# Masking the last group of attention scores on DVE instead of on ACT and POOL

### Which function is being tuned?

```
q, k, v = heads of layernorm(x) @ W_Q, ctx @ W_K, ctx @ W_V     # q, k rotated (xpos)
sim = einsum('bhnd,bhsd->bhns', q, k) * decay_mask               # 0 above the diagonal
ret = einsum('bhns,bhsd->bhnd', sim, v)
ret = group_norm(ret) * silu(query @ g_w.T + g_b)
x   = x + tanh(g_xattn) * (ret @ out_w.T + out_b)
h   = layernorm(x);  top 2 of softmax(h @ Wg)
x   = x + tanh(g_ffn) * (gelu(h @ W1) @ W2 + sum_top2 w_e * gelu(h @ Wu_e) @ Wd_e)
```

### What does the change do?

DVE multiplies the fourth group by the triangle as it does the other three, straight from bX to `sim`. ACT's copy, POOL's multiply and their two semaphores are gone. Whoever waited for the copy or for POOL's product now waits for DVE's count of masks, four a tile instead of three.

```
 # POOL
-                    t = tile_of(SCORE)
-                    if t is not None:
-                        pool.wait_ge(copied, t.at(1, 1))
-                        nc.gpsimd.tensor_tensor(sim[:, 12:16, :], sim[:, 12:16, :],
-                                                const("tri").unsqueeze(1).to_broadcast([P, 4, P]), ALU.mult
-                                                ).then_inc(masked_p, 1)
 # ACT, between the square and xn
-                    t = tile_of(SCORE)
-                    if t is not None:
-                        act.wait_ge(scored, t.at(2, 2))
-                        wait(act, pvt, t.at(1))
-                        nc.scalar.activation(sim[:, 12:16, :], bX, ACT.Copy).then_inc(copied, 1)
 # DVE, mask_round(t, r)
-                    if r == 0:
-                        vec.tensor_tensor(sim[:, 4:8, :], bX, tri.to_broadcast([P, 4, P]), ALU.mult
-                                          ).then_inc(masked, 1)
+                    vec.tensor_tensor(sim[:, 8 * r + 4:8 * r + 8, :], bX, tri.to_broadcast([P, 4, P]), ALU.mult
+                                      ).then_inc(masked, 1)
 # PE, score_round(t, r)
-                    wait(pe, masked, t.at(3, 2 * r))
-                    wait(pe, copied, t.at(1))
+                    wait(pe, masked, t.at(4, 2 * r))
 # PE, PROJ, before the transposes into bT
-                        wait(pe, copied, t.at(1, -2))
+                        wait(pe, masked, t.at(4, -8))
 # PE, SCORE, before the transposes of q and k
-                        wait(pe, copied, w.at(1))
+                        wait(pe, masked, w.at(4))
 # PE, PV, round r
-                            pe.wait_ge(masked, p.at(3, 2 + r))
-                            if r:
-                                pe.wait_ge(masked_p, p.at(1, 1))
+                            pe.wait_ge(masked, p.at(4, 2 + 2 * r))
```

More of the change, by code:

```diff
@@ L264, in build @@
             qs_done, pvh, pvt, rt_out = sem("qs_done"), sem("pvh"), sem("pvt"), sem("rt_out")
-            copied, masked_p = sem("copied"), sem("masked_p")
             stated, sm_done = sem("stated"), sem("sm_done")
```

### What did one profiled run look like?

How to read it: one execution, slowest core, us unless ns; L and a number is a source line. 1 busy time by engine, 2 the same in 40 slices (tenths; PEclk the granted TensorE clock), 3 DMA queues, 4 the chain that set the end, 5 groups by cost and what they waited for, 6 DMA issues and landing times. The chain is left out here.

```text
span 672.2 us, 21643 instructions
## 1 busy us (share of the span) xinstructions
PE 607.2 (90%) x6754; PEld 485.4 (72%) x6755; DVE 441.0 (66%) x1627; ACT 376.9 (56%) x928; POOL 426.9 (64%) x427
## 2 busy tenths in 40 slices
PE   1788999999999999998699499999999999999993
PEld 1567877787777778777589389977777777777772
DVE  5556888888888888888777466654444444444440
ACT  4555664455455445544445175656666766666662
POOL 4578899998989999999974100003565555555554
PEclk9999999999999999999999889999999999999997
DMA  7232211211111111110111297236799778778774
GB/s 266 63 120 65 65 48 51 64 48 47 63 55 50 52 63 47 47 40 26 39 35 50 73 303 242 85 104 111 131 141 137 133 128 132 132 130 130 129 119 57
DMA packets 82373, 64.22 MB, mean 96 GB/s; under 512 B 44402, under 2 KB 74994, under 8 KB 81908
## 3 DMA queue, kind: packets, MB, share of 16 engines
q1 hardware_dynamic: 69012, 45.57, 25.8%
q0 software_dynamic: 13296, 17.83, 16.2%
HBM read 32.04 MB, written 24.02 MB: 83 GB/s over the span
## 5 line engine op out<-in xcount | busy, mean ns | idle before, releaser
L1218 POOL DMA_INDIRECT out<-yb,xg x71 | 111.6, 1572 | 144.8 <-ACT yb L1267 126.8
L416 POOL TENSOR_TENSOR pout<-pin,pexp 128x2 f32<-128x2 f32 x78 | 124.0, 1601 | 23.7 <-DVE pin L746 23.0
L1484 PE MATMUL yD<-WFH,hs 128*128 (+1 forms) x728 | 134.1, 273 | 0.9 <-DVE hs L1351 0.9
L1484 PE MATMUL yD<-WFL,hs 128*128 (+1 forms) x364 | 99.2, 273 | 0.0
L1452 PE MATMUL uA<-WFH,xgs 128*128 x284 | 96.1, 379 | 1.1 <-DVE WFL L1370 1.1
L465 POOL DMA_INDIRECT rows_by_expert<-xn,posi x64 | 65.0, 1016 | 22.4 <-issue 14.9
L1484 PEld LDWEIGHTS yD<-WFH,hs 128*128 128x128 f16 x728 | 71.2, 98 | 8.8 <-issue 1.5
L1335 DVE TENSOR_TENSOR hk<-g,hk 128x256 f16<-128x256 f32 x71 | 30.2, 426 | 60.7 <-ACT hk L1233 60.7
L1351 DVE TENSOR_TENSOR hs<-hT,hs 128x256 f16<-128x256 f32 x71 | 30.2, 425 | 51.8 <-ACT hs L1254 51.8
L1247 ACT ACTIVATE g<-uA 128x512 f32<-128x512 f32 x71 | 42.4, 597 | 35.6 <-PE uA L1452 35.2
L543 ACT ACTIVATE rT<-bR 128x256 f32<-128x256 f32 x32 | 12.3, 384 | 86.1 <-PE bR L984 86.1
(11 more groups left out here) (199 smaller groups left out, 1809.7 us busy)
## 6 DMA issues: line engine op xcount, KB each, us to landing
xg<-rows_by_expert SPq DMA_DIRECT2D x71, 130.0 KB, 2.3
stage<-wf_in SPq DMA_DIRECT2D x36, 256.0 KB, 4.1
X<-x_in SPq DMA_DIRECT2D x32, 128.0 KB, 2.1
ctxb<-ctx_in SPq DMA_DIRECT2D x32, 128.0 KB, 2.1
out<-X SPq DMA_DIRECT2D x32, 128.0 KB, 2.8
hs<-hk SPq DMA_TRANSPOSE x71
out<-yb,xg POOLq DMA_INDIRECT x71, 4.2
rows_by_expert<-pad_in SPq DMA_DIRECT2D x8, 130.0 KB, 3.1
```

What stands on the lines that cost most here:

```text
L416: nc.gpsimd.tensor_tensor(pout[:, m.slot(2), a:b], pin[:, m.slot(2), a:b], pexp[:, a:b], ALU.pow).then_inc(done, 1)
L1218: pool.indirect_dma_start(out_d[:, :], bass.IndirectOffsetOnAxis(ap=xg[:, j % RX, TK:TK + 1].bitcast(I32), axis=0), yb[:, j % YB, :], None ...
L1484: z = mm(yD[p.slot(2)][:, :], st, mo, start=k == 0 and q_ == 0, stop=k == FC - 1 and q_ == 2)
```

### How long did it take before?

| | before |
|---|---|
| median of 3 runs | 673.64 us |
| the profiled execution's own time | 673.96 us |
| its span in the profile | 672.2 us |
| granted TensorE clock, mean of the span | 0.987 |
| PE busy in the span | 607.2 us (90%) |
| DVE busy | 441.0 us (66%) |
| POOL busy | 426.9 us (64%) |
| ACT busy | 376.9 us (56%) |
| POOL's multiply of the fourth group | 41.0 us, 32 times, 1280 ns each |
| DVE's masks from bSS | 44.3 us, 64 times, 691 ns each |

### What was predicted before the run?

The prediction took a DVE and PE ring to bound the first stage: 0.61 us of mask less 0.42 us slack gives 0.19, taken as 0.22 us over some 30 steps, +6.5 us, hence 680 us, range 673 to 687.

### What happened to the run time?

Change in run time: +1.4%.

The changed kernel takes 682.95 us, median of 4 runs (681.43 to 685.92), against 673.88 us before (4 runs): a ratio of 1.0135, 95% interval 1.0096 to 1.0174. It is 9.1 us slower. The profiled execution of it took 685.92 us, its span is 684.1 us.

The account below looks back on a forecast made before the run.

Parts of the forecast that it names:

- The slack: First stage, DVE: X's wait for PE's output product, 8.4 us in 20 times, absorbs 0.42 us of each step.
- the 0.61 us: First stage, DVE's program: one added 512-wide mask, passed on in full to the split of the transposed inputs.
- one price for all steps: First stage: each of some 30 steps grows by 0.22 us, giving +6.5 us.
- POOL's release gives nothing: First stage: no engine waits for POOL, so taking 1.28 us from it releases nobody.
- ACT's release gives almost nothing: First stage: removing ACT's 0.62 us copy ahead of xn gains little; PE's transposes then wait for DVE's last mask.
- strongest way to a faster kernel: First stage: ACT's xn and POOL hold the ring, steps start 0.15 us sooner; 669 us; faster by over 0.5%: chance 0.12.
- The release of bX through DVE: First stage: PE's transposes wait for DVE's last mask, adding a little to the 0.19 us where it delays them.
- the ring: Rest of each first-stage step: DVE and PE alternate through top-2 selection, PE's ranking and the masks, absorbing nothing.

Follow-up runs that it names:

- second trace of the changed kernel: The changed kernel run again with nothing further altered, to get another trace and a partner for the other runs; 683.45 us, ratio 1.0131 against the kernel before.
- first trace of the changed kernel: The profiled execution of the changed kernel from its original measurement against the kernel before; that execution took 685.92 us, the median of its runs was 682.95 us.

### Why was the prediction right, and where its sum was off?

The change was forecast to make the kernel slower, 680 us with a range of 673 to 687; it was measured at 682.95 us, a ratio of 1.0135 (1.0096 to 1.0174).

**The main cause is one more mask of 0.60 us in DVE's program, which is on the path of the step.** It was forecast, and it is shown: with the mask from bSS of the second round done twice and nothing else changed, ACT's copy and POOL's product kept, the kernel took 681.48 us, 7.2 us more than the 674.3 us before it on the same chip. The changed kernel took 683.45 us there.

**The slack was read right.** The prediction set off 0.42 us, X's wait for PE's output product, against the 0.61 us, and expected a step longer by 0.19 to 0.22 us. In the trace after, that wait is gone, and the steps of the loop went from 9.83 to 9.98 us, 0.15 us each. With the doubled mask alone they went to 10.00 us: 0.17 us paid, 0.43 us absorbed.

**The term of the sum that was mis-sized is one price for all steps.** The prediction took some 30 steps at 0.22 us and wrote 6.5 us (the product is 6.6). By the second trace of the changed kernel the 20 loop steps cost 3.0 us in all, 0.15 us each, while the 8 steps ahead of them cost 2.9 us, 0.37 us each, and the end of the first stage 1.6 us: 7.5 us. That 6.5 came so close is in part luck, a loop priced too high against an entry priced too low. The early steps pay for what the prediction took as free, the release of POOL and ACT beside a longer program of DVE: the doubled mask with copy and product kept costs 1.1 us in these 8 steps; the doubled mask with the fourth group neither copied nor masked costs 2.4 us. In the two steps that make 1.1 of the 1.3 us between them, an instruction of DVE is held up by POOL (last section); that this is the cause was not tried by itself. The profiled execution was longer by another 0.7 us ahead of the masks and 1.6 us in the expert stage. The first lies within the spread of the traces, and 1.4 us of the second are absent in the other trace of the same changed kernel. So about 7.5 us of the 9.2 are traced to the first stage, and the rest stays open.

**That POOL's release gives nothing was right for the time as a whole.** POOL was 91% busy (182.55 us of 200), and no wait named it. With its product taken away alone, the kernel took 674.25 us, a ratio of 1.0014 (0.9996 to 1.0033).

**That ACT's release gives almost nothing was wrong by itself, and right in company, but not for the reason given.** The prediction said PE's transposes wait for xn behind the copy only "now and then", and would wait for DVE's last mask instead. With copy and mask both gone the kernel took 669.75 us, 4.5 us less than before: the waits of these transposes, 5.4 us in 20 steps, were gone with them. Most of that stood in the list as "issue", with no releaser named. With DVE's program lengthened by the doubled mask, the kernel without copy and mask took 680.19 us (before it: 673.7), hardly better than with the copy (681.48; before it: 674.3), although its transposes wait for no mask at all. So what swallows the relief is DVE's longer program, not the wait for the mask. The prediction's strongest way to a faster kernel had its first half right (669 us was the price of the relief alone) and its second wrong: the mask does not vanish in DVE's idle time, 26 us in 200. 15 of these are waits for PE (8.6 us for its product of the scores with V, 6.7 us for its transposes), and they were 8.5 and 6.5 us after the change as well.

**The release of bX through DVE is a side cause at most.** PE's transposes wait 0.47 us a step for the new mask. With that mask put ahead of the other, so that bX is free 0.6 us sooner, the kernel took 682.34 us, 1.1 us less than the changed kernel, and the ranges of the two overlap.

### What carries over to other kernels?

An engine that is nearly full (POOL here, 91%) is not for that the one to relieve; look for one that others wait for. Before moving work to an engine with idle time, look at what its idle time consists of: waits for an engine that in turn waits for it can be part of the ring and absorb nothing (15 us of 200 here), and only a wait for something that does not get later with it is slack (8.4 us here, though PE is named in all three waits). Relief and load do not add: a step is as long as its longest chain, so relief beside an engine that becomes the limit is swallowed, and a wait that the profile puts down to "issue" on the path deserves a look at the semaphores in the source before it is taken for small.

### What did the hardware show that was not expected?

A DVE instruction on one column per partition (nm, a product of two small operands) took 1.03 us instead of 0.15, while POOL ran a 128x512 subtraction. The second trace of the changed kernel:

```profile
60.12 1.16 POOL L431 TENSOR_TENSOR WFL<-stage,WFH 128x512 f16<-128x512 f32 x1
...
60.27 1.03 DVE L768 SCALAR_TENSOR_TENSOR nm<-mv,pout 128x1 f32<-128x1 f32 x1
...
61.33 0.60 ACT L564 ACTIVATE xn<-X,nm,pout 128x256 f32<-128x256 f32 x1 [0.56 <-DVE nm L768]
```

The DVE instruction ends at 61.30 us, POOL's at 61.28. It happened in two of the early steps (0.90 us at 41.44 us, 1.03 us here), and xn waits behind it. The other one ends 0.02 us behind POOL's subtraction as well (42.34 and 42.32 us). The group's median is 155 ns:

```profile
L768 DVE SCALAR_TENSOR_TENSOR nm<-mv,pout x64: 149/155/1029, 5.5 to 367.8; 128x1 f32<-128x1 f32 x64
```

In the kernel before, the same step has the two apart, since POOL's product of the fourth group held its subtraction back:

```profile
58.80 0.23 DVE L783 SCALAR_TENSOR_TENSOR nm<-mv,pout 128x1 f32<-128x1 f32 x1
...
59.86 1.27 POOL L432 TENSOR_TENSOR sim<-sim,c 128x512 f32<-128x512 f32 x1 [0.85 <-ACT sim L572]
...
61.09 1.16 POOL L439 TENSOR_TENSOR WFL<-stage,WFH 128x512 f16<-128x512 f32 x1
```

The longest one before was 0.57 us, beside a product of POOL of 0.62 us that ended at 49.86 us; it ended at 49.88 us. The Trainium skill, "SBUF — State Buffer", section "Who interferes with whom", says that a DVE instruction with two SBUF inputs contends with a GpSimd instruction that reads SBUF, and that the order of issue decides which of the two is blocked. The trace agrees: nm has two inputs in SBUF, started 0.15 us behind POOL's subtraction and ended 0.02 us behind it. DVE's masks, with one input in the accumulator, kept their 0.68 to 0.69 us beside POOL's work.

It shows that work taken from POOL can bring the rest of its program earlier, onto DVE's small instructions. With POOL's product alone taken away, nm was held up in three early steps:

```profile
40.48 1.16 POOL L432 TENSOR_TENSOR WFL<-stage,WFH 128x512 f16<-128x512 f32 x1 [2.62 <-ACT WFH L540]
...
40.75 0.90 DVE L776 SCALAR_TENSOR_TENSOR nm<-mv,pout 128x1 f32<-128x1 f32 x1
```

The others took 0.53 and 0.98 us, and yet the 8 early steps took 72.72 us, against 72.50 before: by itself it costs 0.2 us there. Beside the extra mask it matters more. With DVE's mask from bSS of the second round done twice and copy and product kept, nm took 0.15 us at 40.96 us, and the 8 steps 73.56 us; with copy and product gone as well, it took 0.90 and 1.15 us in two steps, which were 0.29 and 0.82 us longer. No run keeps POOL off this one instruction and changes nothing else, so the share is bounded by these 1.1 us and not isolated.

The granted clock is the other thing. In the first trace of the changed kernel it was 0.50, the lower of its two levels (1.2 GHz), between 340 and 345 us, and 1.00 (2.4 GHz) in the second. Here are the two rows, PE's busy time first and the clock behind POOL's:

```profile
340.00:345.00 5.00, 5.00 (x52) 4.51 (x54) 2.35 (x15) 0.54 (x1) 1.62 (x2) 0.50 0.16 57
```

```profile
340.00:345.00 5.00, 4.01 (x76) 3.33 (x73) 2.38 (x15) 1.61 (x3) 2.66 (x3) 1.00 0.16 57
```

It began to fall between 335 and 340 us (a mean of 0.83). Before that PE had done the same in both traces: busy 3.82 us of the 5 from 330 to 335 us, and 2.88 and 2.84 us from 335 to 340. The dip cost the first trace 1.8 us up to the last update of X, so a single trace can mislead by that much.
